# Row tiles transposed partly by DMA, expert weights composed and gathered earlier, in a gated-attention and FFN kernel

## Chip, cores, metric

One Trainium2 chip, all 8 NeuronCores, each with its own batch element of x [8, 4096, 1024]; nothing is exchanged. The metric is the device time of one execution in microseconds (us), that of the slowest core.

## The reference

```python
ln = lambda t: (t - mean(t)) / sqrt(var(t) + 1e-5)          # over the last axis
def attn(x):                                                # S = 4096, D = 1024
    h = ln(x) * ln1_g + ln1_b
    v, o = h @ Wv + bv, sigmoid(h @ Wo + bo)
    log_f, log_i = log_sigmoid(h @ Wf + bf), log_sigmoid(h @ Wi + bi)   # one number a row
    F = cumsum(log_f)
    scores = exp(log_i.T + F - F.T, causal); scores /= scores.sum(-1) + 1e-6
    x = x + o * (scores @ v)
    m = (ln(x) * ln2_g + ln2_b) @ W1 + b1                   # 1024 x 3072
    m = square(max(m, 0.01 * m))
    return x + m @ W2 + b2                                  # 3072 x 1024
def compose(logits, A, B):                                  # 256 experts of rank 64
    vals, idx = top_k(logits, 32); w = softmax(vals)
    return einsum('k,kir,kro->io', w, A[idx], B[idx])
def ffn(x):                                                 # 1024 -> 4096 -> 1024
    return gelu(x @ compose(fc1)) @ compose(fc2)
x = x + ln(attn(ln(x)))
x = x + ln(ffn(ln(x)))
```

The scores depend on the column's and the row's gate numbers alone, so a step over 128 rows needs one 128x128 mask matrix `pm`, and a running state carries the columns before it.

## The kernel before

Each core works on 32 row tiles (`NT`) of 128 rows. Every engine has its own hand-written list of instructions, in order, and engines meet by semaphores alone. SP (SyncE) issues plain DMAs and DMA transposes, GpSimd (POOL) issues indirect gathers and casts and computes 1/sqrt (`rstd`, `rstd1`), ScalarE (ACT) also stores composed weights. The stages:

- **Start.** The list `START` orders row tiles (`x0` to `x5`) and the 512 KB chunks of Wv and Wo (`v0` to `v7`, `o0` to `o7`) alike for SP (load), VectorE (`stats`, and `chunk`, a sum for the biases) and ScalarE (`rows_of_h`, which writes the normalized `hrow` and needs `stats` and `rstd`; and `scale_w`, which makes the bf16 weights). TensorE transposes `hrow` (`to_cols`, 8 matmuls into PSUM, evicted by ScalarE's `take_cols` into `hT`, six buffers), then runs `proj_v(0)`, `bias_row`, the gates and `proj_o(0)`. The top-32 of both logit vectors is found between chunks, in `between`: `topk_rank`, `topk_weight`, `topk_slot`, `topk_place`, which write the row numbers `idxu` that all gathers need. Three small matmuls of TensorE (semaphore `s_tkp`) connect the four.
- **Loop**, step k = 0 to 31: `num(k)`, a composition, `state(k)`, `proj_v(k + 1)`, `to_cols(k + 5)`, a second composition, `gate_z` (at k % 4 == 2, over `hT` of tiles k + 2 to k + 5), `proj_o(k + 1)`. VectorE makes `ob`, `ab`, the state `stS`, and `xs`, which SP stores to `xb_scr`; it also runs `stats(k + 6)`. ScalarE runs `rows_of_h(k + 6)`.
- **First composition**, 64 pieces `compose(j)` of 16 matmuls, block j // 8 of eight: `resw` (8 parts of A, gathered into `sga`, scaled by ScalarE in `scale_a`) times `blk` (B, two buffers, four gathers a block, cast to bf16 on the way). `COMPS` says how many stand in each step: none up to step 4, then two, and one where k % 4 == 3, 47 in all; 17 follow the loop. GpSimd's `gather_after(j)` fills the next block as pieces end; the last four of those gathers, of block 7, stand behind the four `rstd1` of the next stage. In the steps GpSimd also casts W1 and W2 to bf16 scratch.
- **First FFN**, 8 groups of 512 rows: `up(g)`, 24 blocks of 8 matmuls over `h2T` (rows of `xa` normalized by VectorE, transposed by SP's `cols_of_h2`), evicted and squared into `mT`; then `down(u)`, 48 matmuls for each row tile. `down(0)` alone reads blocks 16 to 23 of `mT` first. SP loads `w1a_b` (8 x 768 KB) at the end of the loop and `w2a_b` in the order 4, 5, 0, 1, 2, 3, the last four once all 64 pieces are done.
- **Second composition**, 64 pieces at line 767: `resw2` (from `stg2`, `gather_b2(0..7)`) times `blk2` (named `blkb` in the profile, `gather_a2(n, i)`). Both lie over buffers of the first FFN.
- **Second FFN**: `gT`, then 64 matmuls a row tile (line 794), and on their result `stats1`, `rstd1`, `norm_out` (`yo`), the add of `x1r` (`fo`) and the store.

The path `TP = 32` leaves `cols_of_h`, the DMA transpose of `hrow` into `hT`, without a tile:

```python
def cols_of_h(t):
    e.wait_ge(s_h, t + 1)
    if t >= HT:
        e.wait_ge(s_o, t - HT + 1)
    e.dma_start_transpose(hT3[t % HT], hrow[t % 3]).then_inc(s_hT[t % HT], 16)
```

## Time and profile before

| | |
|---|---|
| three runs, us | 2446.22, 2450.46, 2452.68; median 2450.46 |
| profiled execution, us | 2449.97; span of its slowest core, 7: 2448.4 |
| spans of cores 0 to 7, us | 2430.7, 2441.1, 2441.5, 2428.4, 2427.0, 2442.8, 2440.3, 2448.4 |
| mean granted TensorE clock | 0.981 to 0.985 |
| busy, core 7, us | TensorE 2309.6 (94%), VectorE 956.7, ScalarE 742.1, GpSimd 376.7 |
| DMA busy tenths, first 13 of 40 slices (61.2 us each) | 7 4 7 8 6 7 7 7 5 9 5 4 3 |

Busy time counts an engine's instructions; what is left of the span is waiting. A group of matmuls is printed with the full length of its last one, so two groups that follow each other without a gap overlap by some 0.17 us in print.

### The profile page before, as it was taken

Reading aid. Unit: us, or ns where it says so; the run is one execution under the profiler, and the core shown is the slowest. Engines: PE = TensorE matmul, PEld = TensorE weight load, DVE = VectorE, ACT = ScalarE, POOL = GpSimd, SP = SyncE. Lnnn points to the kernel's source line nnn. Section 1 sums busy time; section 2 is a strip of 40 time slices with the busy share of each in tenths; the row PEclk is TensorE's granted clock in tenths of the full one; section 3 lists DMA queues with packets and bytes.
Section 4 is the critical chain, followed back from the end, with each engine's and each line's share of the span. In section 5 each row is a group of like instructions: output and inputs, shape, how many; then the busy total and the mean of one; then the engine's idle time right before and its main releaser. Section 6 shows DMA issues by size and latency. Waiting matters only on the chain.

```text
span 2448.4 us, 31247 instructions; the slowest of 8 cores (2427.0 to 2448.4 us)
## 1 busy us (share of the span) xinstructions
PE 2309.6 (94%) x11028; PEld 1053.4 (43%) x11028; DVE 956.7 (39%) x1600; ACT 742.1 (30%) x1019; POOL 376.7 (15%) x462
## 2 busy tenths in 40 slices
PE   2779999996999999999998999999999999999998
PEld 2334444442434444444443444444444444444443
DVE  6765666653458767876763000010101010110101
ACT  5453444321324433433344111313031212213030
POOL 1222222201032332232233111000000000000000
PEclk8899999998999999999999999999999999999999
DMA  7478677759543444344338645111211021111101
GB/s 226 135 188 152 143 145 154 142 130 249 163 123 102 126 134 129 112 138 134 80 103 234 157 103 123 49 52 35 69 35 69 18 69 35 52 52 35 52 18 52
DMA packets 133977, 264.36 MB, mean 108 GB/s; under 512 B 74305, under 2 KB 74433, under 8 KB 130369
## 3 DMA queue, kind: packets, MB, share of 16 engines
q1 hardware_dynamic: 116930, 191.06, 25.5%
q0 software_dynamic: 12288, 62.92, 14.9%
q10 hardware_dynamic: 4608, 8.39, 0.9%
q8 instruction: 92, 1.51, 0.3%
q14 instruction: 59, 0.48, 0.1%
HBM read 224.59 MB, written 79.69 MB: 124 GB/s over the span
## 4 chain that ended last, share of the span: by engine, by line
PE 83%; DVE 6%; DMA 4%; issue 4%; ACT 2%; POOL 1%; SPq 1%; DVEq 0%; ACTq 0%; POOLq 0%
PE psC L783 9%; PE psB L794 9%; PE psA L794 9%; PE psA L744 6%; PE psD L640 6%; PE psB L744 6%; PE psC L729 5%; PE psE L783 5%; PE psD L783 5%; PE psC L767 4%; PE psB L553 4%; PE psA L553 3%; PE psD L729 3%; PE psE L729 3%; PE psE L767 2%
## 5 line engine op out<-in xcount | busy, mean ns | idle before, releaser
L803 DVE BATCH_NORM_STATS2 st<-psA 128x6 f32<-128x512 f32 x16 | 11.2, 700 | 779.0 <-PE psA L794 779.0
L783 PE MATMUL psC<-xnT,w1c_b 128*128 128x512 bf16 x1024 | 231.5, 379 | 1.2 <-ACT w2c_b L1260 1.2
L431 POOL TENSOR_TENSOR mva<-mva,powc 128x1 f32<-128x1 f32 x64 | 49.2, 769 | 1160.3 <-DVE mva L820 1160.3
L640 PE MATMUL psD<-blk,resw 128*128 128x512 bf16 x848 | 196.6, 386 | 32.0 <-DMA blk<-b1t,idxu 21.2
L794 PE MATMUL psB<-w2c_b,gT 128*128 128x512 bf16 x1024 | 223.6, 379 | 0.0
L794 PE MATMUL psA<-w2c_b,gT 128*128 128x512 bf16 x1024 | 223.6, 379 | 0.0
L744 PE MATMUL psA<-w2a_b,mT 128*128 128x512 bf16 x768 | 171.7, 383 | 5.5 <-ACT mT L1242 3.4
L729 PE MATMUL psC<-h2T,w1a_b 128*128 128x512 bf16 x768 | 173.5, 379 | 1.8 <-ACT wst L1159 1.3
L744 PE MATMUL psB<-w2a_b,mT 128*128 128x512 bf16 x768 | 168.4, 379 | 0.0
L1082 DVE SCALAR_TENSOR_TENSOR prel<-prel 128x512 f32<-128x512 f32 x192 | 136.7, 725 | 74.7 <-ACT prel L1237 74.7
L783 PEld LDWEIGHTS psC<-xnT,w1c_b 128*128 128x128 bf16 x1024 | 100.1, 98 | 122.2 <-issue 1.6
L794 PEld LDWEIGHTS psB<-w2c_b,gT 128*128 128x128 bf16 x1024 | 100.3, 98 | 120.7
L794 PEld LDWEIGHTS psA<-w2c_b,gT 128*128 128x128 bf16 x1024 | 100.1, 98 | 121.0
L1277 ACT ACTIVATE gT<-psC 128x512 bf16<-128x512 f32 x128 | 76.3, 597 | 211.8 <-PE psC L783 211.8
L640 PEld LDWEIGHTS psD<-blk,resw 128*128 128x128 bf16 x848 | 83.1, 99 | 132.6 <-issue 40.2
L553 PE MATMUL psA<-wv_b,hT 128*128 128x512 bf16 x512 | 121.1, 391 | 5.2 <-ACT wv_b L1124 5.2
L767 PE MATMUL psC<-resw,blkb 128*128 128x512 bf16 x512 | 114.5, 382 | 9.8 <-ACT w2c_b L1260 7.0
L783 PE MATMUL psE<-xnT,w1c_b 128*128 128x512 bf16 x512 | 121.0, 379 | 0.0
L783 PE MATMUL psD<-xnT,w1c_b 128*128 128x512 bf16 x512 | 120.9, 379 | 0.0
L744 PEld LDWEIGHTS psA<-w2a_b,mT 128*128 128x128 bf16 x768 | 75.6, 99 | 99.0 <-issue 10.7
L553 PE MATMUL psB<-wo_b,hT 128*128 128x512 bf16 x512 | 115.7, 379 | 0.0
L729 PEld LDWEIGHTS psC<-h2T,w1a_b 128*128 128x128 bf16 x768 | 74.2, 98 | 95.1 <-issue 7.6
(174 smaller groups left out, 2836.9 us busy)
## 6 DMA issues: line engine op xcount, KB each, us to landing
xs<-x SPq DMA_DIRECT2D x32, 512.0 KB, 12.6
xb_scr<-xs SPq DMA_DIRECT2D x32, 512.0 KB, 10.1
xa<-xb_scr SPq DMA_DIRECT2D x32, 512.0 KB, 3.8
xr<-xb_scr SPq DMA_DIRECT2D x32, 512.0 KB, 3.6
xo<-x SPq DMA_DIRECT2D x32, 512.0 KB, 4.3
x_scr<-yb SPq DMA_DIRECT2D x32, 512.0 KB, 5.1
x1r<-x_scr SPq DMA_DIRECT2D x32, 512.0 KB, 4.1
out<-fo SPq DMA_DIRECT2D x32, 512.0 KB, 2.9
```

The costliest lines, as they stand in the source:

```text
L431: e.tensor_tensor(m[:, 3:4], m[:, 2:3], powc[:, 0:1], op=ALU.pow).then_inc(*po.up())
L553: mm = e.matmul(ps[:, n * 512:(n + 1) * 512], hT[t % HT][:, c * 128:(c + 1) * 128], w[:, c * 1024 + n * 512:c * 1024 + (n + 1) * 512], sta ...
L640: mm = e.matmul(cbank(j), resw[:, (i // 4) * 8192 + q * 512 + (i % 4) * 128:(i // 4) * 8192 + q * 512 + (i % 4 + 1) * 128], blk[n % 2][:, ...
L729: mm = e.matmul(fcb[j % 4], w1a_b[:, c * HA + fb * 128:c * HA + (fb + 1) * 128], h2T[g % 2][:, c * 512:(c + 1) * 512], start=(c == 0), sto ...
L744: mm = e.matmul(psAB[u % 2][:, n * 512:(n + 1) * 512], mT[:, fb * 512 + i * 128:fb * 512 + (i + 1) * 128], w2a_b[:, fb * 1024 + n * 512:fb ...
L767: mm = e.matmul(fcb[j % 4], blk2[n % 2][:, q * 512 + (fb % 4) * 128:q * 512 + (fb % 4 + 1) * 128], resw2[:, h * 8192 + q * 512:h * 8192 + ...
L783: mm = e.matmul(fcb[j % 4], w1c_b[:, o:o + 128], xnT[g % 2][:, c * 512:(c + 1) * 512], start=(c == 0), stop=(c == 7))
L794: mm = e.matmul(psAB[u % 2][:, n * 512:(n + 1) * 512], gT[:, fb * 512 + i * 128:fb * 512 + (i + 1) * 128], w2c_b[:, fb * 1024 + n * 512:fb ...
L803: v.bn_stats(st[p][:, 0:6], src[:, 0:512]).then_inc(*dv.up())
L1082: v.scalar_tensor_tensor(pr, pr, 0.01, pr, op0=ALU.mult, op1=ALU.max).then_inc(s_lk, 1)
L1277: a.activation(gT[:, fb * 512:(fb + 1) * 512], fcb[i % 4], AF.Gelu_apprx_tanh).then_inc(s_ge, 1)
```

## The change

- `PET` lists the row tiles that TensorE transposes: 0 to 9 and the even ones. The eleven odd tiles from 11 to 31 go through `cols_of_h` on SP, and `to_cols` and `take_cols` leave them out.
- `COMPS`: one composition in steps 2 to 5, and from step 6 on as before; 49 stand in the loop and 15 behind it.
- The logits `lrw` are loaded behind `rows`; the ranking's four parts stand at `v3`, `v7`, `x2` and `o0`, and TensorE's matmuls for them move up. `proj_o(0)` stands ahead of `gate_bc(0, 1)` and `bias_row(acco)`; the first gates stand one chunk earlier.
- `sga` has four buffers; four `gather_a` leave before the loop, block 0 of `blk` in step 0, `scale_a` runs in steps 0, 1, 3 and 5. Block 7 is gathered when 48 pieces are done.
- Four buffers `stg2` lie elsewhere, the gathers of the second composition leave earlier, and ScalarE scales three parts ahead of `norm_y`.
- `down(0)` reads its blocks in order. The last row tile is done in two halves of 512 columns.

```diff
-TP = 32
-FIRST = 5
-COMPS = [0 if k < FIRST else (1 if k % 4 == 3 else 2) for k in range(NT)]
+PET = [t for t in range(NT) if t < 10 or t % 2 == 0]
+COMPS = [0, 0] + [1] * 4 + [1 if k % 4 == 3 else 2 for k in range(6, NT)]
...
-    sga = [arena(f"sga{p}", 2048, F32, 96 + 8 * p) for p in range(2)]
+    sga = [arena(f"sga{p}", 2048, F32, (64, 72, 96, 104)[p]) for p in range(4)]
...
-    stg2 = [arena(f"stgb{p}", 2048, F32, 120 + 8 * p) for p in range(4)]
+    stg2 = [arena(f"stgb{p}", 2048, F32, (120, 136, 144, 128)[p]) for p in range(4)]
...
+    def pe_done(t):
+        return len([u for u in PET if u <= t])
+
+    def dma_done(t):
+        return 16 * len([u for u in range(t + 1) if u not in PET and u % HT == t % HT])
...
+    SLOT = (0, 1, 2, 3, 2, 3, 2, 3)
...
                     if s == "x0":
                         e.dma_start(rows, rows_d).then_inc(s_rows, 16)
+                        e.dma_start(lrw, lrow_d.partition_broadcast(128)).then_inc(s_brow, 16)
                     continue
...
-                if s == "v7":
-                    e.dma_start(lrw, lrow_d.partition_broadcast(128)).then_inc(s_brow, 16)
...
             for k in range(NT):
-                if TP <= k + AHEAD < NT:
+                if k + AHEAD < NT and k + AHEAD not in PET:
                     cols_of_h(k + AHEAD)
...
+                    if u == NT - 1:
+                        for n in range(2):
+                            h = slice(512 * n, 512 * n + 512)
+                            e.wait_ge(s_out, u + 1 + n)
+                            e.dma_start(out_d[u * 128:(u + 1) * 128, h], fo[1][:, h]).then_inc(s_os[1], 16)
+                        break
                     e.wait_ge(s_out, u + 1)
                     e.dma_start(out_d[u * 128:(u + 1) * 128, :], fo[u % 2]).then_inc(s_os[u % 2], 16)
...
             def gather_a(q):
                 h, i = q // 4, q % 4
-                if q < 2:
+                if q in (2, 3):
                     e.wait_ge(s_wsc, 16)
                     e.wait_ge(s_wac, 16)
-                else:
-                    e.wait_ge(s_rsc, q - 1)
-                e.indirect_dma_start(sga[q % 2], None, a1t_d, bass.IndirectOffsetOnAxis(idxu[:, 0:1], 0),
-                                     element_offset=(h * 4096 + i) * 2048).then_inc(s_sga[q % 2], 16)
+                if q >= 4:
+                    e.wait_ge(s_rsc, (3, 4, 5, 6)[q - 4])
+                p = SLOT[q]
...
             def gather_after(j):
-                if j >= 8 and j % 8 < 4 and j // 8 + 1 < 8:
+                if j >= 8 and j % 8 < 4 and j // 8 + 1 < 7:
                     e.wait_ge(s_cmm, j + 1)
                     gather_b(j // 8 + 1, j % 8)
...
             for t in range(AHEAD):
                 rstd(t)
             e.wait_ge(s_idx, 1)
+            for q in range(4):
+                gather_a(q)
             for k in range(NT):
                 if k + AHEAD < NT:
                     rstd(k + AHEAD)
-                if k in (0, 2, 4, 6):
-                    q = k
-                    gather_a(q)
-                    gather_a(q + 1)
-                if k in (2, 3):
-                    gather_b(0, 2 * k - 4)
-                    gather_b(0, 2 * k - 3)
-                if k == 7:
+                if k == 0:
+                    for i in range(4):
+                        gather_b(0, i)
+                if k in (2, 4):
+                    gather_a(k + 2)
+                    gather_a(k + 3)
+                if k == 6:
                     e.wait_ge(s_rsc, 8)
                     for i in range(4):
                         gather_b(1, i)
@@ -498,12 +513,11 @@
                     cast(k - 5)
                 for j in range(COMP0[k], COMP0[k + 1]):
                     gather_after(j)
-            for j in range(NLOOP, 48):
-                gather_after(j)
+            e.wait_ge(s_cmm, 48)
+            for i in range(4):
+                gather_b(7, i)
             for u in range(4):
                 rstd1(mv2[u % 2], s_var2, u + 1, s_rs2)
-            for j in range(max(NLOOP, 48), 52):
-                gather_after(j)
             for g in range(NG):
                 if g >= 1:
...
                 if g == NG - 1:
+                    e.wait_ge(s_f1, 24 * (NG - 1))
+                    gather_b2(0)
+                    e.wait_ge(s_h2, NT)
+                    gather_b2(1)
+                    for p in range(2):
+                        e.wait_ge(s_h2T[p], 16 * NT // 2)
+                    gather_b2(2)
                     e.wait_ge(s_f1, 24 * NG)
-                    for q in range(4):
-                        gather_b2(q)
+                    gather_b2(3)
                     for i in range(4):
                         gather_a2(0, i)
+                    for q in (4, 5, 6):
+                        gather_b2(q)
                 for i in range(4):
                     u = 4 * g + i
                     if g == NG - 1 and i == 1:
-                        for q in range(4, 8):
-                            gather_b2(q)
+                        gather_b2(7)
                     if i < 3:
                         rstd1(mv3[u % 2], s_var3, u + 1, s_rs3)
+                        if u == NT - 2:
+                            e.wait_ge(s_r2, 8)
+                            for c in range(4):
+                                gather_a2(1, c)
                         rstd1(mv4[u % 2], s_var4, u + 1, s_rs4)
                         if u + 2 < NT:
                             add_b2(u + 2)
             rstd1(mv3[1], s_var3, NT, s_rs3)
-            e.wait_ge(s_r2, 8)
-            for i in range(4):
-                gather_a2(1, i)
             rstd1(mv4[1], s_var4, NT, s_rs4)
             for n in range(2, 8):
...
                     e.wait_ge(s_S, k)
-                if 1 <= k and k + 4 < TP:
-                    e.wait_ge(s_te, min(k + 5, NT))
+                if 1 <= k and k + 4 in PET:
+                    e.wait_ge(s_te, pe_done(k + 4))
...
-            e.wait_ge(s_ini, 3)
-            e.wait_ge(s_zb8, 1)
+            e.wait_ge(s_ini, 5)
             to_cols(0, psDt)
+
+            e.wait_ge(s_tkv, 2)
+            e.matmul(psB[:, 512:516], ones, tks[:, 16:20], start=True, stop=True).then_inc(s_tkp, 1)
             to_cols(1, psDt)
             e.wait_ge(s_wsc, 8)
             proj_v(0)
-            e.wait_ge(s_wac, 8)
-            bias_row(accv)
-            to_cols(2, psDt)
-
-            e.wait_ge(s_tkv, 2)
-            e.matmul(psB[:, 512:516], ones, tks[:, 16:20], start=True, stop=True).then_inc(s_tkp, 1)
-            to_cols(3, psDt)
             e.wait_ge(s_tkv, 3)
             for w in range(2):
                 for c in range(2):
@@ -674,21 +691,24 @@
                     mm = e.matmul(psB[0:32, 2 * w:2 * w + 2], osc[:, m * 32:(m + 1) * 32],
                                   tks[:, 24 + 2 * m:26 + 2 * m], start=(c == 0), stop=(c == 1))
             mm.then_inc(s_tkp, 1)
-            to_cols(4, psDt)
+            e.wait_ge(s_wac, 8)
+            bias_row(accv)
+            to_cols(2, psDt)
             e.wait_ge(s_tkv, 4)
             e.matmul(psB[:, 520:524], cst[0:32, C_ESEL:C_ESEL + 128], tks[0:32, 40:44], start=True,
                      stop=True).then_inc(s_tkp, 1)
-            e.wait_ge(s_wpr, 1)
+            to_cols(3, psDt)
             gate_z(0)
+            to_cols(4, psDt)
             gate_cols(0)
             gate_bc(0, 0)
+            e.wait_ge(s_wsc, 16)
+            e.wait_ge(s_idx, 1)
+            proj_o(0)
             gate_bc(0, 1)
             e.wait_ge(s_wac, 16)
             e.wait_ge(s_bp, 1)
             bias_row(acco)
-            e.wait_ge(s_wsc, 16)
-            e.wait_ge(s_idx, 1)
-            proj_o(0)
             e.wait_ge(s_bp, 2)
...
                     proj_v(k + 1)
-                    if k + 5 < TP:
+                    if k + 5 in PET:
                         e.wait_ge(s_S, k + 1)
                         to_cols(k + 5, psCt)
...
-                order = list(range(24)) if u else list(range(16, 24)) + list(range(16))
-                for a, fb in enumerate(order):
+                for fb in range(24):
                     if i == 0:
                         e.wait_ge(s_sqd if fb % 2 else s_sqa, 12 * g + fb // 2 + 1)
...
+                    if u == NT - 1:
+                        for n in range(2):
+                            for fb in range(32):
+                                mm = e.matmul(psAB[u % 2][:, n * 512:(n + 1) * 512],
+                                              gT[:, fb * 512 + i * 128:fb * 512 + (i + 1) * 128],
+                                              w2c_b[:, fb * 1024 + n * 512:fb * 1024 + (n + 1) * 512],
+                                              start=(fb == 0), stop=(fb == 31))
+                            mm.then_inc(s_y, 1)
+                        break
...
-            between = {"v0": gate_bias, "x3": topk_rank, "o1": topk_weight, "o3": topk_slot, "o5": topk_place}
+            between = {"v0": gate_bias, "v3": topk_rank, "v7": topk_weight, "x2": topk_slot, "o0": topk_place}
...
-                if s == "o2":
+                if s == "o1":
                     v.wait_ge(s_bm, 1)
                     v.tensor_copy(bvp, psC).then_inc(s_bp, 1)
                     v.wait_ge(s_bp, 1)
                     evac_v(0)
+                if s == "o4":
+                    v.wait_ge(s_ini, 5)
+                    gates1(0)
                 if s == "o5":
-                    v.wait_ge(s_zb8, 1)
-                    gates1(0)
+                    gates2(0)
                 if s == "o6":
-                    gates2(0)
-                if s == "o7":
                     gates3(0)
                     gates4(0, 0)
-                    gates4(0, 1)
+            gates4(0, 1)
             v.wait_ge(s_bm, 2)
             v.tensor_copy(bop, psC).then_inc(s_bp, 1)
             v.wait_ge(s_bp, 2)
...
+            u = NT - 1
+            v.wait_ge(s_yn5, u - 1)
+            for n in range(2):
+                v.wait_ge(s_y, u + 1 + n)
+                v.bn_stats(st[1][:, 6 * n:6 * n + 6], psB[:, n * 512:(n + 1) * 512]).then_inc(*dv.up())
+            v.wait_ge(*dv.now())
+            v.bn_aggr(mv2[1][:, 0:2], st[1]).then_inc(*dv.up())
+            v.wait_ge(*dv.now())
+            v.tensor_scalar(mv2[1][:, 2:3], mv2[1][:, 1:2], EPS, None, op0=ALU.add).then_inc(s_var5, 1)
+            v.wait_ge(s_x1r[1], 16 * NT // 2)
+            v.wait_ge(s_os[1], 16 * (u // 2))
+            for n in range(2):
+                h = slice(512 * n, 512 * n + 512)
+                v.wait_ge(s_yn5, u + 1 + n)
+                v.tensor_tensor(fo[1][:, h], yo[1][:, h], x1r[1][:, h], op=ALU.add).then_inc(s_out, 1)
...
-                if s == "o0":
+                if s == "v2":
                     a.wait_ge(s_tkv, 1)
...
                 if s in TAKE:
                     take_cols(TAKE[s], psDt)
+                if s == "o4":
+                    gates1(0)
                 if s == "o6":
-                    gates1(0)
-                if s == "o7":
                     gates3(0)
                     gates4(0, 0)
+                if s == "o7":
                     gates4(0, 1)
...
-                if k + 5 < TP:
+                if k + 5 in PET:
                     take_cols(k + 5, psCt)
...
-                if k in (1, 3, 5, 6):
-                    q = (0, 0, 0, 2, 0, 4, 6)[k]
+                if k in (0, 1, 3, 5):
+                    q = (0, 2, 0, 4, 0, 6)[k]
                     scale_a(q)
                     scale_a(q + 1)
...
-                    if i < 3:
-                        norm_y(u)
-                        norm_x1(u)
+                    if i >= 1:
+                        norm_y(u - 1)
+                        norm_x1(u - 1)
                     if g == NG - 1:
-                        for q in ((0, 1, 2, 3), (4, 5), (6, 7), ())[i]:
+                        for q in ((0, 1, 2), (3, 4, 5), (6, 7), ())[i]:
...
-            norm_out(NT - 1)
+            a.wait_ge(s_rs5, NT)
+            a.wait_ge(s_out, NT - 2)
+            for n in range(2):
+                h = slice(512 * n, 512 * n + 512)
+                a.activation(yo[1][:, h], psB[:, h], AF.Identity, bias=mv2[1][:, 4:5], scale=mv2[1][:, 3:4]).then_inc(s_yn5, 1)
```

## Rows read from the trace of the kernel before

**Rows 1.** TensorE's waits: waited for: us in total, times, longest

```profile
PE psD L640 <- DMA blk<-b1t,idxu: 21.2, 1, 21.2
...
PE psD L640 <- ACT resw L1129: 9.9, 1, 9.9
...
PE psC L767 <- ACT w2c_b L1260: 7.0, 1, 7.0
...
PE psC L767 <- DMA blkb<-a2t,idxu: 2.8, 1, 2.8
```

**Rows 2.** TensorE's timeline in the loop: start us, us, line, tiles [idle before <-releaser]

```profile
134.67 0.61 PE L573 MATMUL psC<-idb,hrow 128*128 128x128 bf16 x8 [1.53 <-DVE stS L1009]
...
138.57 0.59 PE L616 MATMUL psC<-vt,pm 128*128 128x512 bf16 x2
...
154.06 0.59 PE L616 MATMUL psC<-vt,pm 128*128 128x512 bf16 x2
...
170.43 0.59 PE L616 MATMUL psC<-vt,pm 128*128 128x512 bf16 x2
...
195.58 0.59 PE L616 MATMUL psC<-vt,pm 128*128 128x512 bf16 x2
...
242.97 0.59 PE L616 MATMUL psC<-vt,pm 128*128 128x512 bf16 x2
...
257.99 0.59 PE L616 MATMUL psC<-vt,pm 128*128 128x512 bf16 x2
```

**Rows 3.** VectorE's timeline of the start: ranking first, chunk behind it, first ob

```profile
32.38 0.68 DVE L888 TENSOR_REDUCE tks<-lrw 128x2 f32<-128x512 f32 x1
...
38.97 0.75 DVE L826 TENSOR_SCALAR acco<-stg,cst_sb 128x1024 f32<-128x1024 f32 x1
...
72.85 1.23 DVE L884 TENSOR_TENSOR ob<-psB,bop 128x1024 f32<-128x1024 f32 x1 [2.23 <-PE psB L553]
```

**Rows 4.** TensorE's timeline of the start

```profile
30.31 5.89 PE L553 MATMUL psA<-wv_b,hT 128*128 128x512 bf16 x16 [5.18 <-ACT wv_b L1124]
...
65.75 3.54 PE L654 MATMUL psC<-acco,cst_sb 128*128 128x512 f32 x4
```

**Rows 5.** ScalarE's timeline of the start: hrow of row tile 4, last wo chunk

```profile
47.65 1.24 ACT L1112 ACTIVATE hrow<-xs,mv 128x1024 bf16<-128x1024 f32 x1 [7.65 <-POOL mv L427]
...
60.82 1.13 ACT L1124 ACTIVATE wo_b<-stg,cst_sb 128x1024 bf16<-128x1024 f32 x1
```

**Rows 6.** The chain that ended last, 555 to 640 us

```profile
562.24 10.21 SPq L298
...
589.09 16.67 DMA blk<-b1t,idxu
...
612.46 6.91 PE psA L640 x32
...
637.90 2.10 PE psC L729 x9
```

**Rows 7.** The tile sga: landing of its eight gathers

```profile
DMA to landing us min/median/max: 8.5/13.0/15.1
```

**Rows 8.** VectorE's timeline, ob of steps 30 and 31

```profile
534.20 1.23 DVE L884 TENSOR_TENSOR ob<-psB,bop 128x1024 f32<-128x1024 f32 x1 [5.61 <-PE psB L553]
...
548.87 1.22 DVE L884 TENSOR_TENSOR ob<-psB,bop 128x1024 f32<-128x1024 f32 x1 [5.61 <-PE psB L553]
```

**Rows 9.** The tile h2T: landing of its 32 DMA transposes

```profile
DMA to landing us min/median/max: 2.8/2.8/19.4
```

**Rows 10.** TensorE's timeline, start of down(0) and of down(1)

```profile
679.34 1.89 PE L744 MATMUL psA<-w2a_b,mT 128*128 128x512 bf16 x8
...
698.55 6.64 PE L744 MATMUL psB<-w2a_b,mT 128*128 128x512 bf16 x30
```

**Rows 11.** ScalarE's timeline, the last two scalings of resw2

```profile
1334.84 3.88 ACT L1251 ACTIVATE resw<-stgb,sw 128x2048 bf16<-128x2048 f32 x2
```

**Rows 12.** ScalarE's timeline, norm_out of the last row tile

```profile
2439.75 1.20 ACT L1267 ACTIVATE yo<-psB,mva 128x1024 f32<-128x1024 f32 x1 [12.61 <-POOL mva L433]
```

36 lines of the change are left out of this document (19 added, 17 removed).

## The prediction

> **What bounds the kernel now.** I read the spans of the eight cores first: core 7 is the slowest at 2448.4 us, its clock like the others', so its trace is the one to work on. Then the busy table: TensorE is busy 2309.6 us, 94% of the span (the table above), so only two things can shorten the kernel: TensorE's idle stretches (139 us) and work taken off TensorE. Then TensorE's waits, longest first: one of 21.2 us for a gather of `blk`, one of 9.9 us for a scaled `resw`, one of 7.0 us in the second composition, one of 2.8 us for `blkb` [rows 1]. Then the timeline of each place that the diff touches, which gives the terms below. In the loop, a step that holds two compositions is TensorE without a gap: 15.49 us from one `num` to the next [rows 2]. A step with none is held by the chain VectorE, TensorE, VectorE and leaves TensorE idle, in step 4 for 1.53 us ahead of the transpose [rows 2] and about as long ahead of `state`.
>
> **The sum, part by part.** Times are those of the profiled execution (2449.97 us, span 2448.4); a minus is a gain.
>
> *Start: +7.* The ranking holds VectorE from 32.38 to 38.97, of which all but a short wait for ScalarE, about 6.2 us, is work [rows 3]. Ranked at `v3` it stands ahead of `stats(1)`, and ScalarE, whose list is in order, scales `v4` to `v7` only behind `rows_of_h(1)`. So `proj_v(0)`, which waits for eight scaled chunks, moves from 30.31 to about 36.2 and ends, at its slow 5.9 us, near 42 [rows 4]. The slot matmul is queued on TensorE behind it, and VectorE's `topk_slot` now stands at `x2`, where VectorE arrives near 33. It waits there some 9 us, and `stats(3)`, chunks `o0` and `o1`, the copy of `bvp`, `evac_v(0)` and `stats(4)` are queued behind it: about 10.5 us of work, and 2.5 us more through GpSimd. Row tile 4 reaches ScalarE near 55 in place of 47.65 [rows 5]. From there ScalarE had 14.3 us to the end of the last `wo` chunk at 61.95 [rows 5], which makes about 70. Then `proj_o(0)` (3.6 to 5.9 us), a gate broadcast (about 1), `bias_row(acco)` (1.9 to its slow 3.5 [rows 4]) and the copy of `bop` (1.2) now stand in one line: about 9.5 us, so the first `ob` comes near 79.8, where it was at 72.85 [rows 3]. Bounds: -3 (VectorE's wait does not arise and the earlier `proj_o` is all gain) to +11 (every slow price).
>
> *Steps 2 to 6: -1.* Steps 3 and 4 get a composition for nothing but +0.5: 3.45 us each (32 matmuls in 6.91 [rows 6]) go into the 3.1 us that TensorE idled; uncovered they would cost just that. Step 2's composition needs `resw` 0 to 3, which ScalarE finishes at the end of step 1, and the four gathers of `blk`, which now start behind `rstd(6)`: +2, up to +6 if the gathers land late (the `sga` ones took 8.5 to 15.1 us [rows 7]). Step 5 has one composition in place of two: -3.4. Step 6 opens with composition 4, which wants `resw` 6 and 7; their gathers still leave in step 4, and the scaling ends no sooner than 4 us after step 5's last row work, while step 5 has become 3.4 us shorter: a new wait of 2 to 5 us, +3. Sum +2.1. Ahead of it stands the old place of that wait: step 7 took 25.15 us where its like, step 11, takes 15.02 [rows 2]: -10.1.
>
> *Transposes: -7.* Steps 30 and 5 both hold two compositions, and step 30 has no transpose: 14.67 us between its `ob` and the next [rows 8] against 15.49 [rows 2], so 0.82 us for each tile taken off TensorE, eleven tiles, -9.0. ScalarE's eleven evictions, about 1 us each, cost nothing before and give nothing. What is added: SP issues `cols_of_h(k + 6)` once `hrow` is there, about 9 us into step k. The first reader is `gate_z` near the end of step k + 1, every fourth step, 18 us later. The same kind of DMA took 2.8 us to land at the median and 19.4 at most [rows 9]. That most was beside 6 MB of weight loads; the loop's DMA engines are about 70% busy (the slices in the table above). I allow +2; bounds 0 to +12 (six `gate_z`, each 2 us late). Queued behind the SP issue are a store and a row load with two steps in hand.
>
> The Trainium skill (TensorE: Matmul & The Clock Gate, Part 4: PE-mode transpose) gives a 128x128 bf16 transpose about 275 ns inside a kernel. By that, 88 of them would be worth 24 us and not 9. The trace disagrees: 0.82 us for eight with their wait.
>
> *Tail of the first composition: -29.* From `ob(31)` at 548.87 [rows 8] to `up(0)` at 637.90 [rows 6] 89.0 us pass. After the change 16 compositions of 3.45 us are left (49 stand in the loop, one of them behind `num(31)`), with 0.2 for the rest of `num` and 1.6 for the last eviction: 57.0, so -32. The wait of 21.2 us arose because GpSimd's last four gathers stood behind four `rstd1`, whose `xa` load stood behind a transpose that SP took 10.2 us to issue; the last gather landed 16.67 us after its issue [rows 6]. Now they leave after composition 47, near 545 to 550 on the old clock, and are needed at composition 56, at 576.7. They share the DMA engines with 6 MB of `w1a_b` loads, and push those, `xa(3)` and the last `h2T` transpose back, which `up(0)` wants at 605. I take +3; bounds 0 to +15. That is the step with most room.
>
> The Trainium skill (DMA: Bandwidth & Descriptors, SWDGE vs HWDGE vs iDMA) says that each DMA engine round-robins between the queues of the two kinds. By that neither the gathers nor the loads starve, which fits a small wait on both sides; no row shows the two together.
>
> *`down(0)`: -9.* It took 19.2 us (679.34 to 698.55) [rows 10] where its 48 matmuls need 10.4, since it began with blocks 16 to 23 of `mT`, the last to be made. In order 0 to 23 the same blocks are read 7 us later. `w2a_b` 0 is now read first and loaded third of six; its load is issued as `up(0)` begins, whose 24 blocks last 41 us, twice the longest landing in these rows. -8.8; if the late blocks are later still, -5.
>
> *Second composition: -10.* `resw2` was complete only at 1338.7 [rows 11], since its second four gathers stood behind a residual's work. Now three of the first four leave during `up(7)`, the fourth and three more by 1288 and the eighth near 1302, once the fourth is scaled. With up to 15.1 us to land [rows 7] and 1.94 for a scaling [rows 11], the eighth is scaled near 1320. Composition 4 wants it at 1332, 7.0 us before it could start. Compositions 8 to 11 then find `blkb` loaded, since its gathers leave near 1320 too. The 7.0 and 2.8 us of [rows 1] go. If the DMA queue is slower than that, 7 us stay: bounds -11 to -3.
>
> *Last tile: -1.7.* The statistics of half a tile (0.6), half an `yo` (its 1.20 [rows 12] halves) and half an `fo` come off the path behind the last matmul.
>
> Sum: 7 + 2.1 - 10.1 - 7 - 29 - 8.8 - 10 - 1.7 = -57.5. 2449.97 - 57.5 = 2392.5; the profiled execution is 0.5 us under the median of 2450.46, so about **2393 us**.
>
> **Rivals.** (1) *Queued transfers keep their stalls*: the gathers of block 7 or the `h2T` transposes come 10 to 15 us late at the tail, or `resw2` stays late. For it: the tail's DMA engines were full already, and the change adds 4 MB there. Against: 27 us of lead. It gives back 12 to 22 us: 2405 to 2415. (2) *The start costs nothing*: VectorE does not sit in `topk_slot`. For it: VectorE idled in the start before, 2.23 us right ahead of its first `ob` [rows 3], and a wait could move into such gaps. Against: the order of both lists. It gives 2376 to 2386. (3) *A transpose takes more of TensorE than the two steps show*, because part of it hides in the matmuls around it: at 2.2 us for each of eleven tiles 24 us come back and not 9, 2378. Against it are [rows 2, 8], two whole steps that differ by 0.82. The page named above has this case. (4) *Slower than before*: `gate_z` waits in order for DMA transposes. It reads them 18 us behind their issue; six reads, so at 28 us to landing each loses 10 us, which eats the whole gain, and beyond it the kernel is slower, 2450 and up. The most seen is 19.4 us [rows 9]. (5) *The moves don't act*: the waits move to another buffer of the same gathers. Then only transposes, `down(0)` and the last tile count: 2449.97 - 17.5 + 7 = about 2440.
>
> **How the numbers follow.** My sum with its bounds (2387 to 2400) 0.55; (1) 0.21; (2) 0.16; (3) 0.02; (4) 0.02; (5) 0.04. The range reaches from (2)'s middle to (1)'s upper end, 2378 to 2414, which leaves out 2 in 10 with half of (2), (4), (5) and a part of the bounds. All but (4) are faster by over 0.3% (7 us), which is about what can be told from no change: 0.96 faster, 0.02 within, 0.02 slower.
>
> **What the profile after would show.** Right: VectorE idle some 9 us ahead of `topk_slot`, first `ob` near 80; no TensorE wait above 4 us for `blk` behind composition 48; step 7 near 15 us; even steps from 6 to 26 at 14.7; `down(0)` near 10.4; no wait for `w2c_b` at its second four. Wrong: a TensorE wait for `hT` from a DMA, a wait for `h2T` or `blk` over 5 us at the tail, or a first `ob` before 75.

## The result, and the profile after

The changed kernel takes **2408.65 us** (four runs, 2403.1 to 2411.79) against 2450.46 us for the kernel before; the ratio is 0.983 with the 95% interval 0.9801 to 0.9858. A second measurement of it gave 2407.95 us, 0.9826 (0.9809 to 0.9843). Some executions ran in a slower state, with one die at a lower granted clock; every time here is the median of the others. The forecast was 2393, within 2378 to 2414, and faster: the sign and the range hold, the size does not. 41.8 us came of the 57.5 that the sum had, and most steps came out as worked out; the two that did not are below. The profiled execution took 2403.1 us.

Its eight cores first: span of a core, mean granted TensorE clock.

```profile
core 1: 2390.9 us, clock 0.991
...
core 3: 2401.5 us, clock 0.989
...
core 7: 2399.7 us, clock 0.989
```

The mean clock explains no difference between the cores: it is level over them. But the metric is that of the slowest of eight cores, and that core is 10.6 us behind the fastest. Core 7 can be compared with itself in the kernel before, stage by stage (each stage from the start of one group of TensorE to that of another; `num` is line 638 now):

| stage of core 7 | before, us | after | difference | forecast |
|---|---|---|---|---|
| span start to `num(0)` | 72.78 | 85.22 | +12.4 | +7 |
| steps 0 and 1 | 24.1 | 25.0 | +0.9 | 0 |
| steps 2 to 6 | 73.7 | 75.1 | +1.4 | +2.1 |
| step 7 | 25.2 | 15.0 | -10.2 | -10.1 |
| steps 8 to 30 | 353.0 | 351.8 | -1.2 | -7 |
| `num(31)` to `up(0)` | 89.3 | 58.2 | -31.1 | -29 |
| `down(0)` | 19.2 | 10.4 | -8.8 | -8.8 |
| second composition to second FFN | 233.9 | 222.3 | -11.6 | -10 |
| second FFN, last tile | 896.2 | 895.5 | -0.7 | -1.7 |

What lies between these stages, `up(0)` and the first FFN from `down(1)` on, is the same in both. The differences sum to -48.9; the spans differ by 48.7. (The 7 us of the transposes cover one tile more than steps 8 to 30 hold: tile 11 belongs to step 6.)

**The start.** VectorE's timeline on core 3 (start us, us, line, tiles, [idle before <-releaser]), the rank, the slot, the bias and the first `ob`:

```profile
18.00 0.68 DVE L916 TENSOR_REDUCE tks<-lrw 128x2 f32<-128x512 f32 x1
...
42.70 0.15 DVE L955 COPY tks<-psB 32x4 f32<-32x4 f32 x1 [7.84 <-PE psB L691]
...
80.43 1.23 DVE L1004 COPY bop<-psC 128x1024 f32<-128x1024 f32 x1 [1.04 <-PE psC L676]
81.90 1.23 DVE L912 TENSOR_TENSOR ob<-psB,bop 128x1024 f32<-128x1024 f32 x1 [0.24 <-DVE bop L1004]
```

TensorE's on the same core, and under it ScalarE's last chunk of `wo_b`:

```profile
37.29 4.96 PE L575 MATMUL psA<-wv_b,hT 128*128 128x512 bf16 x16 [5.18 <-ACT wv_b L1168]
42.18 0.41 PE L691 MATMUL psB<-tks,osc 128*32 128x2 f32 x8
...
71.64 6.54 PE L575 MATMUL psB<-wo_b,hT 128*128 128x512 bf16 x16 [3.42 <-ACT wo_b L1168]
...
78.45 1.88 PE L676 MATMUL psC<-acco,cst_sb 128*128 128x512 f32 x4
...
111.57 5.30 PE L662 MATMUL psD<-blk,resw 128*128 128x512 bf16 x16 [4.77 <-DMA blk<-b1t,idxu]
```

```profile
70.26 1.13 ACT L1168 ACTIVATE wo_b<-stg,cst_sb 128x1024 bf16<-128x1024 f32 x1
```

The order of events is as foreseen, with the wait of `topk_slot` at 7.84 us on this core and 9.35 on core 7: it stands because the slot matmul is queued behind `proj_v(0)`. The line from the end of the last chunk of `wo_b` to the first `ob` takes 9.2 to 9.6 us on seven cores, for a forecast of 9.5; on core 3 it is 10.5 (71.39 to 81.90), with `proj_o(0)` at 6.54 us. TensorE's granted clock is 0.55 from 71.6 to 78.2 us there, behind an idle stretch of 3.42 us, and 1.00 in the bias row after it: the slow price is that of the lower of its two levels, 1.2 and not 2.4 GHz.

What came late is the last chunk itself: it ends between 71.4 and 75.4 us over the cores, and at 75.40 on core 7, for a forecast of 70. On core 7 the delay begins with the first chunk of Wv, which VectorE now waits for; before and after:

```profile
10.94 0.75 DVE L826 TENSOR_SCALAR accv<-stg,cst_sb 128x1024 f32<-128x1024 f32 x1
```

```profile
14.04 0.75 DVE L854 TENSOR_SCALAR accv<-stg,cst_sb 128x1024 f32<-128x1024 f32 x1 [3.19 <-DMA stg<-wv]
```

From there it is handed on: `proj_v(0)` starts at 39.80 (forecast 36.2), row tile 4 reaches ScalarE at 60.00 (forecast 55). From the start of the ranking to `num(0)` 63.5 to 64.9 us pass on each of the eight cores, so that their difference in the start is made before the ranking. The wait is 0.2 to 3.3 us on seven cores; before it was 0.24 at most. In SP's queue the load of `lrw` stands ahead of that chunk now, which it did not before; that this is the cause is likely and not shown, since no run moved it back.

The last row of TensorE's above is the first composition of step 2: four `blk` gathers late by 4.77 us.

**Steps 5 to 8.** TensorE on core 7, the `num` of steps 5, 6, 7 and 8 and the wait in step 6:

```profile
155.19 0.59 PE L638 MATMUL psC<-vt,pm 128*128 128x512 bf16 x2
...
167.22 0.59 PE L638 MATMUL psC<-vt,pm 128*128 128x512 bf16 x2
170.12 3.61 PE L662 MATMUL psD<-blk,resw 128*128 128x512 bf16 x16 [2.31 <-ACT resw L1173]
185.21 0.59 PE L638 MATMUL psC<-vt,pm 128*128 128x512 bf16 x2
...
200.24 0.59 PE L638 MATMUL psC<-vt,pm 128*128 128x512 bf16 x2
```

Step 5 takes 12.03 us where it took 15.49 [rows 2], step 6 has the new wait of 2.31 us for `resw` and takes 17.99, step 7 takes 15.03 in place of 25.15.

**The tail and what follows it.** TensorE on core 7: `num(31)`, the second piece behind it, `up(0)`, `down(0)` and `down(1)`:

```profile
552.05 0.59 PE L638 MATMUL psC<-vt,pm 128*128 128x512 bf16 x2
...
557.00 3.61 PE L662 MATMUL psD<-blk,resw 128*128 128x512 bf16 x16 [0.89 <-ACT wst L1203]
...
610.25 3.61 PE L749 MATMUL psC<-h2T,w1a_b 128*128 128x512 bf16 x16 [1.30 <-ACT wst L1203]
...
651.69 10.52 PE L763 MATMUL psA<-w2a_b,mT 128*128 128x512 bf16 x48
662.05 10.52 PE L763 MATMUL psB<-w2a_b,mT 128*128 128x512 bf16 x48
```

The 21.2 us of [rows 1] and the stalls of [rows 6] are gone: 58.2 us on each of the eight cores, 1.2 more than TensorE needs. On core 7 the four gathers of block 7, issued from 549.5 to 553.2 us, took 7.4 to 24.1 us to land, so the 27 us of lead were nearly used up, and just enough. In the second composition no wait over 1 us is left, where [rows 1] had 7.0 and 2.8. The next is this, of TensorE's waits on core 7 (us in total, times, longest), ahead of the second FFN; it stood there before too:

```profile
PE psC L802 <- ACT w2c_b L1305: 1.2, 1, 1.2
```

**The last tile.** VectorE on core 3, the two halves' statistics and their adds:

```profile
2383.41 0.70 DVE L1137 BATCH_NORM_STATS2 st<-psB 128x6 f32<-128x512 f32 x1 [1.02 <-PE psB L812]
2390.32 0.70 DVE L1137 BATCH_NORM_STATS2 st<-psB 128x6 f32<-128x512 f32 x1 [6.21 <-PE psB L812]
...
2393.75 1.36 DVE L1147 TENSOR_TENSOR fo<-yo,x1r 128x512 f32<-128x512 f32 x2 [2.16 <-ACT yo L1329]
```

From the second statistics to the end of the add 4.8 us pass; before, the add ended at 2442.42 on core 7, 5.8 us behind the first statistics at 2436.60. So 1.0 us came off that path, and the stage gave 0.7 us to the span.

**The loop.** Steps 8 to 30 took 353.0 us on every core before (353.0 to 353.2). Now they take 346.3 to 346.8 on cores 1, 2, 4 and 5, some 6.5 less, and 348.8, 349.6, 351.8 and 355.5 on cores 6, 0, 7 and 3. On core 3 step 11 takes 23.0 us in place of 15.0. VectorE there, and TensorE behind it:

```profile
254.64 0.69 DVE L831 BATCH_NORM_STATS2 st<-xs 128x6 f32<-128x512 f32 x1 [6.18 <-DMA xs<-x]
```

```profile
259.43 1.01 PE L595 MATMUL psC<-idb,hrow 128*128 128x128 bf16 x8 [6.88 <-DVE stS L1037]
```

VectorE waits for row tile 17. SP had issued its load 30 us earlier, right behind a transpose and a store (SP's timeline of core 3):

```profile
221.94 1.45 SPq L291 DMA_TRANSPOSE hT<-hrow  x1
223.48 0.53 SPq L353 DMA_DIRECT2D xb_scr<-xs  x1
224.10 0.62 SPq L285 DMA_DIRECT2D xs<-x  x1
```

The DMA slices of the 45 us from 200 to 245 (40 slices of 1.1 us: busy tenths of the engines, GB/s that they moved):

```profile
DMA  0029399900038999998990099399899749999997
GB/s 0 0 70 120 40 420 415 644 0 0 4 131 353 342 237 162 124 106 131 260 262 0 1 196 40 22 63 110 56 70 59 100 69 171 306 382 264 264 162 144
```

From 227 to 237 us, behind the transpose and beside two gathers, the engines are mostly full and move 22 to 110 GB/s; from 238 to 242 us, as full, they move 264 to 382. The transpose lands at 238.7, 16.8 us after its issue. Over a longer stretch, 160 to 480 us of core 3, the busy tenths (slices of 8 us), the packets, and the queue `q1`, which holds SP's plain loads, its stores and its transposes (packets, MB, their time as a share of 16 engines), stand so, first in the changed kernel, then in the experiment with every tile on TensorE:

```profile
DMA  8699969999956464999697637797894566778758
...
DMA packets 22255, 50.02 MB, mean 156 GB/s; under 512 B 12128, under 2 KB 12128, under 8 KB 21857
...
q1 hardware_dynamic: 16178, 23.08, 27.9%
```

```profile
DMA packets 11696, 47.41 MB, mean 148 GB/s; under 512 B 1568, under 2 KB 1568, under 8 KB 11302
...
q1 hardware_dynamic: 5622, 20.47, 18.2%
```

Ten of the eleven transposes land in this stretch (the last is issued at 475.17 us): the 2.61 MB more are ten tiles of 262 KB. They are 10,556 packets more in that queue, 1056 each, nearly all under 512 B, and 9.7% of 320 us, 31 us of all sixteen engines, 3.1 us each. A tile's 262 KB in 3.1 us is 85 GB/s; the queue without them runs at 20.47 MB in 58 us, 352 GB/s. The price is higher where the engines are full: in the 45 us around the late load `q1` holds 40.5% of the engines' time against 20.2% with every tile on TensorE, 9.1 us more for two transposes' packets. And up to 248 us, where this late load falls, the first row has nines but for three slices: there is hardly room. The Trainium skill (DMA: Bandwidth & Descriptors, Latency and other measured facts) gives a DMA transpose 261 GB/s with a non-contiguous middle dimension and more without; an estimate by it would be 1.0 us for the 256 KB of a tile. The trace disagrees: 3.1 us, three times that.

### The profile page after: what moved, and what is told of

It reads as the page before. It is cut to its first block, busy times and chain, and to the rows that moved or that the text cites. A ratio compares the mean times of both kernels' runs of the same rounds, so it can differ in the third digit from the quotient of the medians.

```text
span 2401.5 us, 31030 instructions; the slowest of 8 cores (2390.9 to 2401.5 us)
## 1 busy us (share of the span) xinstructions
PE 2298.2 (96%) x10940; PEld 1048.4 (44%) x10940; DVE 957.7 (40%) x1601; ACT 731.6 (30%) x1009; POOL 377.5 (16%) x462
## 3 DMA queue, kind: packets, MB, share of 16 engines
q0 software_dynamic: 12288, 62.92, 14.7%
## 4 chain that ended last, share of the span: by engine, by line
PE 80%; DVE 6%; DMA 5%; issue 4%; ACT 2%; SPq 1%; POOL 1%; DVEq 0%; ACTq 0%; POOLq 0%
PE psC L802 9%; PE psA L822 9%; PE psB L822 9%; PE psB L763 7%; PE psA L763 7%; PE psC L786 5%; PE psD L802 5%; PE psE L802 5%; PE psD L662 4%; PE psC L749 4%; PE psB L575 3%; PE psD L749 3%; PE psE L749 3%; PE psA L575 3%; DMA xs<-x 2%
## 5 line engine op out<-in xcount | busy, mean ns | idle before, releaser
L444 POOL TENSOR_TENSOR mva<-mva,powc 128x1 f32<-128x1 f32 x64 | 48.9, 764 | 1115.3 <-DVE mva L848 1103.2
L822 PE MATMUL psB<-w2c_b,gT 128*128 128x512 bf16 x960 | 209.6, 379 | 0.0
L822 PEld LDWEIGHTS psB<-w2c_b,gT 128*128 128x128 bf16 x960 | 93.8, 98 | 113.4
L575 PE MATMUL psB<-wo_b,hT 128*128 128x512 bf16 x512 | 120.6, 390 | 3.4 <-ACT wo_b L1168 3.4
L763 PEld LDWEIGHTS psB<-w2a_b,mT 128*128 128x128 bf16 x768 | 75.1, 98 | 90.6
```

Of the source, the lines that this page charges most:

```text
L444: e.tensor_tensor(m[:, 3:4], m[:, 2:3], powc[:, 0:1], op=ALU.pow).then_inc(*po.up())
L575: mm = e.matmul(ps[:, n * 512:(n + 1) * 512], hT[t % HT][:, c * 128:(c + 1) * 128], w[:, c * 1024 + n * 512:c * 1024 + (n + 1) * 512], sta ...
L763: mm = e.matmul(psAB[u % 2][:, n * 512:(n + 1) * 512], mT[:, fb * 512 + i * 128:fb * 512 + (i + 1) * 128], w2a_b[:, fb * 1024 + n * 512:fb ...
L822: mm = e.matmul(psAB[u % 2][:, n * 512:(n + 1) * 512], gT[:, fb * 512 + i * 128:fb * 512 + (i + 1) * 128], w2c_b[:, fb * 1024 + n * 512:fb ...
```

## The experiments

Twelve runs were made, of which the first is the changed kernel itself. All but number 7 are edits of the changed kernel. The cost of a stage is read on all eight cores, since a time of the run is that of the slowest.

**The changed kernel again.**

> The changed kernel itself, timed beside the next three. Both theories: 2403 to 2412 us, 0.983 of the kernel before. The slowest core is one that waits 4 to 8 us for a row load in the loop (VectorE at bn_stats, step 11 or 15); the fastest cores do not wait.

2407.95 us (2406.15 to 2410.27), ratio 0.9826 (0.9809 to 0.9843): the result repeats. Steps 8 to 30 take 346.2 to 359.8 us here, and the cores that lose most are now 5 and 2, and not 3 and 7: which core is hit changes from execution to execution.

**1. Every tile on TensorE.**

```diff
-PET = [t for t in range(NT) if t < 10 or t % 2 == 0]
+PET = list(range(NT))
```

> All 32 row tiles transposed by TensorE again, all else as changed. My theory: the eleven DMA transposes give TensorE some 7 us back on every core (0.8 at a two-composition step, 0.5 where the step held other slack) and cost the slowest core 4 to 8 us, since a store queued behind a transpose lands late and the next row load waits for it. So this kernel is 0 to 4 us slower than the changed one, its num(8) to num(31) 353 us on every core with no wait for xs, and its cores lie closer together. Rival (the transposes are pure gain, the wait for the row load is ordinary DMA traffic): 7 to 9 us slower than the changed one, with the wait for xs still there.

2405.22 us (2403.97 to 2406.99), ratio 0.9815 (0.9798 to 0.9831). Steps 8 to 30 take 352.4 to 352.7 us on every core, with no wait for `xs` in them. Loads of `xs` from 160 to 480 us land so on core 3, here and then in the changed kernel:

```profile
DMA to landing us min/median/max: 5.4/9.2/14.7
```

```profile
DMA to landing us min/median/max: 3.1/8.7/30.4
```

So the DMA transposes give TensorE 6.2 us in these steps on an undisturbed core (352.6 less 346.4), which hold ten of the eleven tiles: 0.62 us a tile, not 0.82. Tile 11 gives 0.46 in step 6. They lose it again, and how shows in the spans of all cores of four executions: the mean core takes 2400.0 us here and 2398.1 in the changed kernel, 1.9 us more, but the slowest core takes 2403.8 here and 2406.5 there (for the changed kernel eight executions of both measurements). A late row load hits one or more of the eight cores, and the metric takes the one that it hits worst.

The expectation had this kernel 0 to 4 us slower than the changed one; it is some 3 us faster, and the two intervals overlap. What is clear of noise is that the gain of 6 us is not there. The expectation also had the store land late and the load wait for it. On core 3 SP issued the load of tile 17 0.6 us behind the store, without a wait: it is the load itself that took 30.4 us.

**2. Every tile from the eleventh on by DMA.**

```diff
+PET = list(range(10))
```

> All row tiles from 10 on transposed by DMA, 22 in place of 11. My theory: TensorE gets another 7 us back, but the waits for row loads come oftener and on more cores, 5 to 20 us on the slowest: 0 to 12 us slower than the changed kernel, with num(8) to num(31) differing by over 5 us between cores. Rival (pure gain): 6 to 8 us faster.

2418.8 us (three executions, 2416.81 to 2420.14), ratio 0.9869 (0.9848 to 0.9889), 11 us slower than the changed kernel and the slowest of the set but for the one of the tail alone. Steps 8 to 30 take 346.6 to 370.7 us, and the waits for `xs` add up to 42 us on core 3, in six waits of 12.3 at most. VectorE there:

```profile
211.46 0.69 DVE L831 BATCH_NORM_STATS2 st<-xs 128x6 f32<-128x512 f32 x1 [11.18 <-DMA xs<-x]
...
339.45 0.69 DVE L831 BATCH_NORM_STATS2 st<-xs 128x6 f32<-128x512 f32 x1 [12.30 <-DMA xs<-x]
```

Twice the transposes make the waits several times as long: the theory that the loads are what gives them back holds.

**3. The transpose issued behind the store and the row load.**

```diff
                 if k >= 1 and k + 8 < NT:
                     load_x(k + 8)
+                if k + AHEAD < NT and k + AHEAD not in PET:
+                    cols_of_h(k + AHEAD)
```

> SP issues each DMA transpose behind the step's store and row load in place of ahead of them. My theory: the store lands before the transpose takes the engines, so the row load is not late: the wait of VectorE for xs falls from 4 to 8 us to under 2 on the slowest core, and the kernel is 3 to 6 us faster than the changed one. Rival (the transpose slows every transfer that is in flight, whatever the order): same time as the changed kernel, within 2 us. A third outcome, gate_z waiting for a transpose that leaves later, would show as TensorE waiting for hT from a DMA.

2411.87 us (2410.64 to 2415.88), ratio 0.9844 (0.9826 to 0.9862), no faster where 3 to 6 us were expected. The waits for `xs` in the loop are gone on all eight cores, and rival (4) of the prediction appears in their place: the transpose is now the one that lands late. Core 2, SP's issue, its landing, and TensorE's `gate_z` of step 10:

```profile
226.52 1.15 SPq L285 DMA_DIRECT2D xs<-x  x1
227.83 8.48 SPq L291 DMA_TRANSPOSE hT<-hrow  x1
```

```profile
DMA to landing us min/median/max: 28.7/28.7/28.7
```

```profile
256.65 0.35 PE L606 MATMUL psE<-wpr,hT 128*128 128x2 bf16 x8 [12.10 <-DMA hT<-hrow]
```

Step 10 takes 29.2 us on this core, 28.7 on core 6, 17.0 to 20.8 on cores 0, 1, 3 and 7, and 15.5 on cores 4 and 5. It is the stretch of slow DMA that costs, whatever stands last in it; order only chooses who waits. The expectation had named this as its third outcome.

**4. The ranking's two small matmuls ahead of `proj_v(0)`.** The matmuls of `topk_slot` and `topk_place`, with their waits, move from behind `proj_v(0)` to ahead of it:

```diff
+            e.wait_ge(s_tkv, 3)
...
+            mm.then_inc(s_tkp, 1)
+            e.wait_ge(s_tkv, 4)
+            e.matmul(psB[:, 520:524], cst[0:32, C_ESEL:C_ESEL + 128], tks[0:32, 40:44], start=True,
+                     stop=True).then_inc(s_tkp, 1)
             e.wait_ge(s_wsc, 8)
             proj_v(0)
```

> The changed kernel with the two small matmuls of topk_slot and topk_place queued on TensorE ahead of proj_v(0) in place of behind it. My theory: the start got 10 us longer in the changed kernel because VectorE sits 7.8 us in topk_slot for a matmul that stands behind proj_v(0). Here that wait is under 1 us, VectorE waits some 3 us for bias_row(accv) instead, row tile 4 reaches ScalarE near 51 in place of 56, the first ob comes 4 to 6 us earlier, and the kernel is 4 to 6 us faster than the changed one. Rival (the start is bound by ScalarE's scaling of the chunks, the wait covers nothing): first ob and time as in the changed kernel.

2402.44 us (2399.02 to 2409.58), ratio 0.9823 (0.9795 to 0.9851): too wide to tell by the time. The profile tells it: `num(0)` at 76.9 to 81.7 us over the cores where it was 81.8 to 85.2, 4 us earlier on the mean, and VectorE no longer waits for the slot; on core 2 it waits 4.51 us, later, for `bvp`. Some of its spare time only moved.

**5. The bias row ahead of `proj_o(0)`.**

```diff
+            gate_bc(0, 1)
+            e.wait_ge(s_wac, 16)
+            e.wait_ge(s_bp, 1)
+            bias_row(acco)
             e.wait_ge(s_wsc, 16)
             e.wait_ge(s_idx, 1)
             proj_o(0)
```

> The changed kernel with gate_bc(0, 1) and bias_row(acco) ahead of proj_o(0), as in the kernel before. My theory: bias_row then runs while ScalarE still scales the last chunk, and the copy of bop beside proj_o(0), so the first ob comes 3 to 4 us earlier (81.9 to about 78.3) and the kernel is 3 to 4 us faster. Rival (moving proj_o(0) up was a gain, since proj_o is the longer one): first ob and kernel 1 to 3 us later.

2405.67 us (2404.42 to 2408.06), ratio 0.9825 (0.9808 to 0.9842). `num(0)` at 78.0 to 82.2 us, 3 us earlier. Two losses hide it: step 2 takes 20.6 us on the mean core for 18.5, with waits for `blk` of up to 7.1 us, and core 3 waited 12.8 us for `xs`.

**6. Block 0 of `blk` gathered ahead of the loop.**

```diff
             for q in range(4):
                 gather_a(q)
+            for i in range(4):
+                gather_b(0, i)
...
-                if k == 0:
-                    for i in range(4):
-                        gather_b(0, i)
```

> The changed kernel with the four gathers of block 0 of blk issued ahead of the loop, behind the fourth sga gather. My theory: TensorE's wait for blk in step 2 (3 to 5 us, and the slow matmuls after it) goes, step 2 takes 16 to 17 us in place of 17.5 to 20.5, and the kernel is 1 to 4 us faster. Rival (ScalarE's scaling of resw 2 and 3 ends just as late): step 2 stays above 17.

Inconclusive in time: 2407.53 us (2405.32 to 2437.94), 0.9875 with the interval 0.9782 to 0.9967. In the profile step 2 takes 15.6 to 17.5 us on every core, where it took 17.5 to 20.4, but steps 8 to 30 reached 358.7 on one core, again with late row loads.

**7. The kernel before with the gathers of block 7 moved, and nothing else.**

```diff
+            e.wait_ge(s_cmm, 48)
+            for i in range(4):
+                gather_b(7, i)
             for u in range(4):
                 rstd1(mv2[u % 2], s_var2, u + 1, s_rs2)
```

> The kernel before with one edit: the four gathers of block 7 leave once 48 pieces are done, ahead of the four rstd1. My theory: from num(31) to up(0) 65 us on every core in place of 81 to 89 (17 compositions behind the loop), no wait for blk, at most 2 us for h2T: 16 to 24 us faster than the kernel before, so 2427 to 2433. Rival (the gathers then fight the w1a_b loads, and the wait goes over to h2T or w1a_b): 0 to 8 us faster.

2439.73 us (2433.72 to 2444.19), ratio 0.9959 (0.9944 to 0.9975), 9 to 10 us where 16 to 24 were expected. `num(31)` to `up(0)` takes 69.2 to 73.2 us on the eight cores, in place of 81.0 to 89.3, 14 us on the mean. 65 was expected, with no wait; there still is one, at composition 56, of 5.7 us on cores 2 and 4 and of 2.3 on core 3, and slow pieces behind it. Core 3:

```profile
591.02 5.30 PE L639 MATMUL psD<-blk,resw 128*128 128x512 bf16 x16 [2.33 <-DMA blk<-b1t,idxu]
```

Of the 27 us that the tail gives in the changed kernel on the mean core, about half is this move. The rest is put down to the two compositions more in the loop (6.9 us) and the lead that they give; no run has these alone. Of the 14 us of the stage, 9.8 reach the mean core over all executions; where the other 4 went was not found.

**8 to 11. All of it together.** Four kernels with edits 4 and 5. Two leave the row tiles to TensorE, with and without edit 6; two send only the odd tiles from 23 on by DMA, five in place of eleven. In the texts below, "the run before" is the kernel of 4, 5 and 6 with every tile on TensorE in the first, and that of 4 and 5 in the third:

```diff
-PET = [t for t in range(NT) if t < 10 or t % 2 == 0]
+PET = [t for t in range(NT) if t < 22 or t % 2 == 0]
```

> As the run before, but block 0 of blk gathered in step 0 as in the changed kernel. Theory: num(0) at 77 to 81 us, step 2 between 16 and 22 us by core (it waits for blk), steps 8 to 31 at 352.6 us, 2396 to 2404 us. If the early gathers of block 0 cost more in the start than they give in step 2, this one is the faster of the two; the theory has it 1 to 3 us slower. Rival (gains eaten later): 2405 to 2409.

> The changed kernel with the slot and place matmuls of the ranking ahead of proj_v(0), the bias row ahead of proj_o(0), block 0 of blk gathered ahead of the loop, and every row tile transposed by TensorE. Theory (three start edits are worth 5 to 8 us together, and the DMA transposes nothing net because late row loads eat what they save): num(0) at 76 to 80 us in place of 82 to 85, step 2 at 17.6 or less on every core, steps 8 to 31 at 352.6 us on every core, 2394 to 2402 us, ahead of the changed kernel's 2408. Rival A (the start's gain is eaten later, since the loop is held by DMA landings): 2405 to 2409. Rival B (the early gathers of block 0 make the start's weight loads late): num(0) at 82 or later, 2403 to 2408.

> As the run before (two moves in the start), but the odd row tiles from 23 to 31 go by DMA, five in place of eleven. The late row loads of the changed kernel fell on steps 11 and 15, and the five late transposes are issued from step 17 on. Theory (a transpose by DMA is harmless once the DMA engines have room): no wait for xs over 2.5 us, steps 8 to 31 at about 349 us (352.6 less five times 0.7) on every core, 2393 to 2401 us, 3 us ahead of the run before. Rival (the late loads move along with the transposes): waits for xs of 3 to 7 us in steps 17 to 27, steps 8 to 31 between 349 and 360, 2400 to 2408 us.

> The changed kernel with all three moves in the start (the ranking's two matmuls ahead of proj_v(0), the bias row ahead of proj_o(0), block 0 of blk gathered ahead of the loop) and DMA transposes for the odd row tiles from 23 on alone. Theory, additive: num(0) at 74 to 78 us, step 2 at 15.5 to 17.6, steps 8 to 31 at 349.6 us on every core, 2391 to 2394 us, 2 to 3 us ahead of the better of the two runs that it joins. Rival (the moves do not add, since an earlier loop meets the DMA traffic of the start): steps 6 to 15 longer on some cores, 2394 to 2398 us.

| kernel | median us | ratio to the kernel before, 95% | `num(0)` | step 2 | steps 8 to 30 |
|---|---|---|---|---|---|
| the changed one | 2408.65 | 0.983, 0.9801 to 0.9858 | 81.8 to 85.2 | 17.5 to 20.4 | 346.3 to 355.5 |
| 4, 5, all TensorE | 2397.83 | 0.9791, 0.9778 to 0.9804 | 73.6 to 77.5 | 17.6 to 21.1 | 352.5 to 352.6 |
| 4, 5, 6, all TensorE | 2394.74 | 0.9777, 0.9764 to 0.979 | 73.6 to 77.8 | 15.5 to 17.6 | 352.6 to 352.8 |
| 4, 5, late DMA | 2396.02 | 0.9784, 0.9771 to 0.9797 | 73.3 to 76.7 | 15.6 to 20.7 | 349.5 to 349.8 |
| 4, 5, 6, late DMA | 2391.67 | 0.976, 0.9723 to 0.9797 | 73.1 to 77.9 | 15.5 to 17.6 | 349.7 to 349.9 |

All four medians beat both kernels; the intervals of the last three lie clear below the changed kernel's first one, that of the first touches it. Among themselves the four are not told apart by their intervals; it is the stages that tell them. These are where the theory had them, but for `num(0)`, which came 2 to 3 us earlier than the first two texts had it: the moves of the start give 8 us together, block 0 gives 2 to 3 in step 2, and five late transposes 3 us of the loop on every core, with no late load. (`num(0)` to `num(1)` rose on two cores of the last kernel, to 13.5 and 15.8 us from 12.1, and steps 0 and 1 of experiment 6 by 1 to 2 us on two cores; in both block 0 is gathered early. The cause is open.) Their row loads from 160 to 480 us land, on core 3 of the last kernel, in

```profile
DMA to landing us min/median/max: 2.7/8.6/13.3
```

The start of the last kernel on core 7, TensorE, where the last chunk of `wo_b` ends at 70.23 and the first `ob` starts at 78.00, 7.8 us in place of 9.6 (75.40 to 84.98):

```profile
35.58 0.56 PE L688 MATMUL psB<-tks,osc 128*32 128x2 f32 x8 [1.06 <-DVE tks L949]
...
39.71 5.91 PE L574 MATMUL psA<-wv_b,hT 128*128 128x512 bf16 x16 [1.69 <-ACT wv_b L1167]
...
69.93 3.75 PE L675 MATMUL psC<-acco,cst_sb 128*128 128x512 f32 x4
73.47 4.43 PE L574 MATMUL psB<-wo_b,hT 128*128 128x512 bf16 x16
```

The slot no longer waits for `proj_v(0)`, and the bias row runs while ScalarE still scales the last chunk. The slowest core is 2.1 us above the mean of the eight over five executions, where the changed kernel's is 8.4 above it.

## Why the prediction was right and where it was wrong

- *Start: +7*, the first step that failed, by size: +12.4 on core 7 (+8.6 to +14.2 over the cores). The order of events was right, with the wait of `topk_slot` at 7.84 to 9.45 us for 9, and so was the line behind the last chunk, 9.6 us on core 7 for 9.5. The term that was off is the end of that chunk, 75.40 us for 70. Some 3 us of it stem from the first chunk of Wv, on which VectorE starts 3.1 us later than before: the sum put nothing on it, though the change moves a load ahead of it. The other 2 us gather in the chain behind it. The bound of +11 was too low. Edits 4 and 5 show what the two orders cost that were foreseen: with both, 8 us come back on the mean core, while core 7 of the last kernel still waits 3.4 us for that chunk.
- *Steps 2 to 6*: the working sums +2.1, while the heading of that paragraph says -1; the sum went by +2.1, and the heading is a slip. Measured +1.4 on core 7: step 2 +3.3 (forecast +2, for the `blk` gathers), steps 3 and 4 nothing, step 5 -3.5, step 6 +1.6 (forecast +3). Over the other cores, where step 2 takes up to 20.4 us, it is up to 2.4 more. *Step 7*, -10.2 for -10.1.
- *Transposes: -7*, the second that failed. The gain on TensorE is 0.6 us a tile and not 0.82: with all tiles on TensorE the even steps take 15.1 and 16.3 us by turns, with the DMA's 14.7 and 15.5, so some give 0.4 and some 0.8, and the one pair of steps that was read had the larger. The text's even steps "at 14.7" are half of them at 15.5. The price was looked for in the wrong reader: `gate_z` never waited long in the changed kernel, and "queued behind the SP issue are a store and a row load with two steps in hand" was called enough. That cover, 24 us for tile 17, is what failed: the load took 30.4. What was missed is that a transpose takes 3.1 us of all DMA engines, and that near steps 8 to 15 they are nearly full already. With a metric that takes the slowest core, 6 us of gain became nothing, or a loss of some 3 (experiment 1).
- *The Trainium skill's 275 ns a transpose* (TensorE: Matmul & The Clock Gate, Part 4: PE-mode transpose), weighed ahead of the result: eight of them are 2.2 us by an estimate from it, and the runs have 0.6 for eight. The row was the better guide, and high itself.
- *Tail: -29*: -31.1 on core 7, no stall left; rival (1), that the tail's stalls stay, did not happen. Yet 2408.65 lies in its 2405 to 2415 and outside the 2387 to 2400 of the sum with its bounds: that the range held the result is owed to a rival whose mechanism did not act, and is luck. The lead of the gathers was nearly used up, 24.1 us of 27.
- *`down(0)`*: -8.8 as forecast. *Second composition: -10*: -11.6, so `resw2` was in time. *Last tile: -1.7*: -0.7.
- The forecast was made from core 7, the slowest core before and the one with the longest stalls (tail 89.3 us, mean of cores 85.2). Stalls that are alike on all cores after the change, as the tail's, give more on the slowest core than on the mean; waits that fall on one core at random give less. The mean core went from 2437.5 to 2395.7 us in the profiled executions, 41.8 us. The profiled execution is also 5.5 us below the median of its four, as in the others the slowest core is 8 to 11 us above the mean of the eight, and in it 5.8.

So 15.7 us above the forecast: 8.8 on core 7 (start 5.4, steps 0 and 1 0.9, loop 5.8, last tile 1.0, less 4.5 in the other terms, and 0.2 outside the stages), 1.8 because core 3 is now the slowest and not core 7, and 5.1 since the profiled execution is 5.5 below the median where the forecast allowed 0.5.
